# Where two tables are worked out and a mask is built in a two-layer attention and expert kernel

### Which function is being tuned?

```python
# x: 8 batches x 256 rows x 256; 16 heads; 8 experts
x = x + _L0_xattn_ref(_layernorm(x), ctx, ctx, mask, ...)      # masked with an int mask per batch
x = x + _L0_ffn_ref(_layernorm(x), router_w, router_b, we_gate, we_up, we_down)
x = x + _L1_xattn_ref(_layernorm(x), ctx, mask_BxS2, ...)      # keys masked by one row of 8 x 256 flags
x = x + _L1_ffn_ref(_layernorm(x), Wr, W1, W2)                 # one expert per row, with a capacity

# _L0_ffn_ref: each row goes to its two best experts
topk_weights, topk_indices = jax.lax.top_k(x_flat @ router_w + router_b, k=2)
topk_weights = jax.nn.softmax(topk_weights, axis=-1)
# the (row, expert) pairs are sorted by expert
ff_gate = jax.lax.ragged_dot(sorted_tokens, we_gate, group_sizes)
ff_up = jax.lax.ragged_dot(sorted_tokens, we_up, group_sizes)
ff_out = jax.lax.ragged_dot(jax.nn.silu(ff_gate) * ff_up, we_down, group_sizes)
output = jnp.zeros_like(x_flat).at[sorted_token_idx].add(ff_out * sorted_weights[:, None])
```

### What was edited?

VectorE's second table, one chain at tile 8 of the loop before, is done in four pieces at tiles 7, 8, 9 and 10. The rows' places, one chain at tile 19 before, are done in three pieces at tiles 19, 21 and 23, and the weights of the mix follow at tile 25 in place of 21. The operations are the same and so is their order. GpSimd's masking of layer 1's keys moves from behind the last rows of layer 0 into the last iteration of layer 0's attention.

```diff
 (GpSimd, iteration of attention)
                 if layer == 0 and at > 1:
                     list_rows(at - 2)
+                if layer == 0 and not more:
+                    pool.wait_ge(s["valid_in"], 32)
+                    pool.tensor_scalar(neg_row[:, :], ok_row[:, :], 0.0, NEG, ALU.is_equal, ALU.mult).then_inc(s["neg_done"], 1)
...
             list_rows(B - 1)
-            pool.wait_ge(s["valid_in"], 32)
-            pool.tensor_scalar(neg_row[:, :], ok_row[:, :], 0.0, NEG, ALU.is_equal, ALU.mult).then_inc(s["neg_done"], 1)

 (VectorE, tables)
-            def second_table():
-                n = TILES - FULL_TILES
+            def second_counts():
                 dve.wait_ge(s["r0_total"], 2)
                 used_tiles(ps[7][:, 4 * QC * NE:4 * QC * NE + NE], full, TABLE_A)
                 table_link(dve.tensor_tensor(used_n[:, :], used_n[:, :], take_a[:, :], ALU.subtract), TABLE_A + 3)
                 tile_ends(used_n, TABLE_A + 3)
-                tile_places(FULL_TILES, n, used_n, TABLE_A + 5)
+            def second_places():
+                (the first four operations of tile_places)
+            def second_experts():
+                (the last three operations of tile_places)
+            def second_table():
                 (the last five operations, as before)
...
-            def row_places():
+            def row_starts():
                 (four operations of 128x8)
+            def row_limits():
                 (three operations of 128x256)
+            def row_places():
                 (the other four)

 (VectorE, loop over tiles)
+                if j == 7:
+                    second_counts()
                 if j == 8:
+                    second_places()
+                if j == 9:
+                    second_experts()
+                if j == 10:
                     second_table()
                 if j == FULL_TILES + 2:
+                    row_starts()
+                if j == FULL_TILES + 4:
+                    row_limits()
+                if j == FULL_TILES + 6:
                     row_places()
-                if j == FULL_TILES + 4:
+                if j == FULL_TILES + 8:
                     mix_weights()
```

More of the change, by code:

```diff
@@ L1611, in second_table @@
                 tile_ends(used_n, TABLE_A + 3)
-                tile_places(FULL_TILES, n, used_n, TABLE_A + 5)
+            def second_places():
+                n = TILES - FULL_TILES
+                j = tile_j[:, 0:n]
+                table_link(dve.tensor_tensor(past[:, 0:n, :], j.rearrange("p (j o) -> p j o", o=1).broadcast_to([1, n, NE]),
+                                             over_experts(end0[0:1, :]).broadcast_to([1, n, NE]), ALU.is_ge), TABLE_A + 6)
+                table_link(dve.tensor_tensor(past_n[:, 0:n, :], past[:, 0:n, :], over_experts(used_n[0:1, :]).broadcast_to([1, n, NE]), ALU.mult), TABLE_A + 7)
+                table_link(dve.tensor_reduce(tile_f[:, 0, 0:n], past[:, 0:n, :], AX_X, ALU.add), TABLE_A + 8)
+                table_link(dve.tensor_reduce(tile_f[:, 1, 0:n], past_n[:, 0:n, :], AX_X, ALU.add), TABLE_A + 9)
+            def second_experts():
+                n = TILES - FULL_TILES
+                table_link(dve.scalar_tensor_tensor(out=tile_f[:, 2, 0:n], in0=tile_f[:, 0, 0:n], scalar=float(LIST // P), in1=tile_j[:, 0:n],
+                                                    op0=ALU.mult, op1=ALU.add), TABLE_A + 10)
+                table_link(dve.tensor_tensor(tile_f[:, 2, 0:n], tile_f[:, 2, 0:n], tile_f[:, 1, 0:n], ALU.subtract), TABLE_A + 11)
+                table_link(dve.tensor_scalar(tile_e[:, FULL_TILES:], tile_f[:, 0, 0:n], float(NE - 1), None, ALU.min), TABLE_A + 12)
+            def second_table():
+                n = TILES - FULL_TILES
                 table_link(dve.tensor_tensor(past[:, 0:n, :], over_experts(iota8[0:1, :]).broadcast_to([1, n, NE]),
@@ L1619, in second_table @@
                 table_link(dve.tensor_scalar(tile_at[:, FULL_TILES:], tile_f[:, 2, 0:n], float(P), None, ALU.mult), TABLE_B)
-            def row_places():
+            every = [P, TOP_K * T, NE]
+            def row_starts():
                 at = TABLE_B
-                rows, every = TOP_K * T, [P, TOP_K * T, NE]
                 table_link(dve.tensor_tensor(start_b[:, :], end0[:, :], used_n[:, :], ALU.subtract), at + 1)
@@ L1629, in row_places @@
                 table_link(dve.tensor_scalar(limit_a[:, :], take_a[:, :], float(P), None, ALU.mult), at + 4)
+            def row_limits():
+                at = TABLE_B
                 table_link(dve.tensor_tensor(own[:, :, :], over_experts(limit_a[:, :]).broadcast_to(every),
```

### What does the profiler show before the change?

The page is one execution under the profiler, slowest core; times in us unless marked ns, Lnnn a source line. Parts: engine busy times, 40 slices in busy tenths (PEclk is TensorE's granted clock), DMA queues, the critical chain, the costliest instruction groups (busy, mean ns, idle before and its releaser), DMA issues. The chain is left out here.

```text
span 905.1 us, 14367 instructions
## 1 busy us (share of the span) xinstructions
PE 734.3 (81%) x4644; PEld 486.4 (54%) x4644; DVE 559.6 (62%) x1450; ACT 342.7 (38%) x708; POOL 379.2 (42%) x649
## 2 busy tenths in 40 slices
PE   1668899989998897999925777878887955999995
PEld 1434555555554454666612444544454434999995
DVE  1255777778776436353457568888888763646552
ACT  0303345345443432222111236335544452556552
POOL 7731553765663324000066155666654151232232
PEclk9587999999999889999966789999998886999998
DMA  8492745855879322222226342254244133664640
GB/s 267 109 242 43 208 129 180 263 169 162 251 204 365 112 76 82 83 87 89 65 75 160 70 128 75 78 137 119 73 111 127 31 110 108 184 176 126 181 110 7
DMA packets 107979, 121.55 MB, mean 134 GB/s; under 512 B 13660, under 2 KB 94428, under 8 KB 107858
## 3 DMA queue, kind: packets, MB, share of 16 engines
q1 hardware_dynamic: 97810, 106.19, 39.6%
q0 software_dynamic: 6784, 12.33, 5.5%
q10 hardware_dynamic: 3312, 2.11, 0.9%
HBM read 71.87 MB, written 49.45 MB: 134 GB/s over the span
## 5 line engine op out<-in xcount | busy, mean ns | idle before, releaser
L823 ACT ACTIVATE prob<-ps 128x512 f32<-128x512 f32 x256 | 138.5, 595 | 240.5 <-PE ps L1055 142.3
L1350 DVE TENSOR_REDUCE mx<-ps 128x2 f32<-128x512 f32 x256 | 167.1, 686 | 64.2 <-PE ps L1028 41.2
L1025 PE MATMUL ps<-qk 97*128 97x256 bf16 x512 | 107.7, 297 | 29.9 <-DVE mx L1350 20.2
L1052 PE MATMUL ps<-qk 100*128 100x256 bf16 x512 | 96.8, 284 | 14.2 <-DMA qk<-m_parts 9.2
L1069 PE MATMUL ps<-prob,v 128*32 128x256 f32 x1024 | 88.1, 423 | 20.8 <-DVE oT L1378 12.2
L1025 PEld LDWEIGHTS ps<-qk 97*128 97x128 bf16 x512 | 40.2, 102 | 98.3 <-DVE mx L1350 68.3
L1219 PE MATMUL ps<-w_place,prob 128*128 x156 | 76.8, 616 | 1.7 <-ACT prob L907 1.7
L758 POOL DMA_INDIRECT out<-eo,y_slot x24 | 36.4, 1518 | 98.2 <-ACT eo L957 89.2
L616 POOL DMA_INDIRECT xn_all<-y_tiles,y_slot x32 | 31.0, 968 | 104.6 <-DMA y_tiles<-prob 96.1
L1052 PEld LDWEIGHTS ps<-qk 100*128 100x128 bf16 x512 | 49.4, 103 | 45.0 <-issue 16.3
L1307 PE MATMUL ps<-w,hT_high 128*128 128x256 f32 (+1 forms) x384 | 70.3, 283 | 0.0
(11 more groups left out here) (205 smaller groups left out, 1411.5 us busy)
## 6 DMA issues: line engine op xcount, KB each, us to landing
x_lists<-gate SPq DMA_DIRECT2D x16, 1024.0 KB, 9.3
w_raw<-in_w SPq DMA_DIRECT2D x16, 1024.0 KB, 7.0
k_parts<-ks SPq DMA_DIRECT2D x16, 384.0 KB, 2.7
q_parts<-qs SPq DMA_DIRECT2D x16, 384.0 KB, 2.7
qk<-q_parts SPq DMA_DIRECT2D x32, 192.0 KB
qk<-k_parts SPq DMA_DIRECT2D x32, 192.0 KB
prob<-x_lists SPq DMA_DIRECT2D x39, 128.0 KB, 2.0
y_tiles<-prob SPq DMA_DIRECT2D x39, 128.0 KB, 1.7
```

The lines of the kernel that those rows point to most:

```text
L823: ins = act.activation(prob[:, u % 4, 2 * half:2 * half + 2, :], ps[2 * (u % 2) + half][:, :].rearrange("p (h s) -> p h s", h=2), ACT.Exp, ...
L1025: ins = pe.matmul(bank[:, j * S:(j + 1) * S], qk[0:ROW_MASK + 1, b.p, 0, h, c * P:(c + 1) * P], qk[0:ROW_MASK + 1, b.p, 1, h, :], start=(j ...
L1052: ins = pe.matmul(bank[:, j * S:(j + 1) * S], qk[0:ROWS, b.p, 1, h, c * P:(c + 1) * P], qk[0:ROWS, b.p, 0, h, :], start=(j == 0), stop=(la ...
L1350: dve.tensor_reduce(mx[:, c, 2 * pair:2 * pair + 2], mps[k % 2][:, :].rearrange("p (h s) -> p h s", h=2), AX_X, ALU.max).then_inc(s["mx_do ...
```

### What were the times without the change?

| what | value |
|---|---|
| time, median of 3 runs | 915.72 us (907.2 to 923.16) |
| profiled execution: time / span | 906.81 us / 905.1 us |
| TensorE busy | 734.3 us, 81% of the span |
| VectorE busy | 559.6 us, 62% |
| ScalarE busy | 342.7 us, 38% |
| GpSimd busy | 379.2 us, 42% |
| mean granted TensorE clock | 0.903 |

### Did it help?

Faster: a run takes 1.0% less time than it did.

| what | before | changed |
|---|---|---|
| time, median of 20 runs each | 915.89 us (907.2 to 925.99) | 910.73 us (896.12 to 920.11) |
| profiled execution: time / span | 906.81 / 905.1 us | 917.56 / 915.8 us |
| mean granted TensorE clock in it | 0.903 | 0.887 |
| TensorE busy | 734.3 us | 745.2 us |
| VectorE busy | 559.6 us | 567.9 us |

The medians are 5.16 us, or 0.56%, apart. The ratio of the times is 0.9895 with a 95% interval of 0.9861 to 0.9929. It is formed from the runs within 1.5% of each kernel's fastest, and as the changed kernel's times spread wider (12 of its 20 runs lie above that, 5 of 20 before), its 1.05% is more than the medians show; the ratios further down are formed the same way.

What follows compares the result with a forecast made beforehand. TensorE was taken to bound layer 0's expert loop, at 3.02 us a tile. About 7.8 us regained there less 3 us lost in the attention's tail gave 4.8 us gained: 910 us, range 901 to 917.

Steps and rivals of the forecast that it cites:

- sum of 4.8 us gained: Whole kernel: 7.8 us gained in layer 0's expert loop less 3 us put down for the attention's tail.
- nearly all of 7.83 us: Layer 0's expert loop, second table: two tiles take 13.87 us in place of 6.04; nearly all the loss comes back.
- The rows' places, counted as nothing: Layer 0's expert loop: cutting the chain of the rows' places into pieces was counted as no gain.
- getting in each other's way in SBUF: Second table: the 4.21 us subtraction, starting 0.33 us after GpSimd's masking, read as the two engines colliding in SBUF.
- The term for the attention's tail: Layer 0's attention tail: moved masking holds the normalisation, VectorE loses about 2 us; with some slow clock, 3 us lost.
- The slow clock after the wait: Attention's tail: TensorE runs slow for some time after waiting for VectorE; included in the 3 us put down.
- The strongest way to the other side: Attention's tail held for most of the masking's 7.11 us, TensorE slow for longer: about 9 us lost against 7.8, giving 917 us.

### Why was the prediction right, and which term was mis-sized?

The main cause of the measured outcome is that GpSimd's masking holds operations of VectorE, and the change meets this hold twice. In the loop over tiles it takes the hold off the second table. In the kernel before, a subtraction of 128x8 elements lasted 4.21 us there; unheld it lasts 0.17 us. From the fifth gate/up product of layer 0's experts to the first key product of layer 1 the time fell from 116.89 to 108.96 us, by 7.93 us. With the tables left in one chain and only the hold taken away (the masking put behind the second table), it fell to 110.90 us. So 5.99 us came from the hold and 1.94 us from cutting the chains. With the chains cut and the masking left where it was, the hold fell on another operation (4.65 us long) and the stretch took 112.92 us.

In the attention's tail, where the change puts the masking, it holds the first table instead. TensorE's wait there grew from 0.63 us to 6.96, 5.73 and 7.38 us in three executions, so 5.1 to 6.75 us were lost. Moving the masking thus gave back about as much as it gained, and the 1.2 to 2.8 us that are left of the 7.93 us are about what cutting the chains brought.

Point by point:

- The forecast of 910 us (901 to 917; its sum of 4.8 us gained, taken from the 915.7 us before, gives 910.9) and the measured median of 910.73 us agree, and so do the direction and the size: 0.56% lower, within 2%.
- The loop was to give back nearly all of 7.83 us. It gave 7.93 us. The rows' places, counted as nothing, gave 0.38 us: before, two tiles there took 3.30 and 3.12 us in place of 3.02 each; with the change none of them is longer. Two tiles near the table's end, 3.19 and 3.12 us long, take 0.27 us back, so 7.83 + 0.38 - 0.27 = 7.94.
- The 4.21 us were read as VectorE and GpSimd getting in each other's way in SBUF. The runs show that the masking holds the operation, and which operations it holds. Three kinds of operation behave differently beside the same masking of about 7.11 us. Those with two SBUF inputs are held until 4.5 to 4.7 us after it starts. An operation with one SBUF input and a constant (line 1599 of the changed kernel) is held until the masking's end, to within 0.1 us, in all four executions traced with the masking there. Reductions, and operations that read from PSUM, aren't held.
- A rule that fits this is in the Trainium skill, SBUF — State Buffer, section "Who interferes with whom": VectorE and GpSimd share one pair of ports, a VectorE operation with two SBUF inputs contends with GpSimd's reads, one in a 2-port mode (which an operation with a constant can enter) with GpSimd as a whole, and a reduction never. The trace agrees: 4.11 us for the subtraction, 2.57 us for the operation with a constant, 0.22 us for the reduction; in which mode the second one ran, the trace doesn't show.
- The term for the attention's tail was mis-sized: the masking, put there, was to hold one normalisation for about 2 us, and with some slow clock to cost 3 us. It cost 5.1 to 6.75 us. The step took the masking's start against VectorE's chain from the trace before as fixed, and it moves between executions. In the trace before, GpSimd came free 7.2 us ahead of the point where TensorE begins its wait (302.64 against 309.81 us); in the three executions of the changed kernel the masking started 3.3, 4.5 and 2.9 us ahead of that point. So it fell on the first table, where it holds an operation with two SBUF inputs and then one with a constant, together 5.5 to 7.1 us long; the forecast had no term for the second of them. Only in the kernel with the masking moved alone was the normalisation the one held by the moved masking, for 4.25 us. The slow clock after the wait cost nothing more: from those values to the first gate/up product it was 9.10 us before and 9.09 us after.
- The strongest way to the other side, about 9 us lost in the tail and 917 us in all, did not come about; the longest wait seen was 7.38 us, 6.75 us more than before.

What the traces account for is smaller than the medians' difference: 7.93 us less 5.1 to 6.75 us is 1.2 to 2.8 us, against 5.16 us. The rest isn't settled: three executions of the changed kernel whose traces were read took 917.56, 902.93 and 924.65 us, with most of that spread ahead of the tail and behind the loop, and nothing here shows that the remainder belongs to the change. That the forecast met the median so closely is thus in part luck: its sum of 4.8 us had a tail too small, and with the tail as measured it would have come to about 1 to 2.7 us.

Moving the masking was no gain in itself. Alone it left the time where it was (median 915.49 us against 914.68 us before; ratio 0.9962, 0.9912 to 1.0012), and with the pieces alone the kernel was as fast as with both (ratio 0.9884 against 0.9895). Put behind the second table, the masking held no operation in the loop or the tail.

### What carries over to other kernels?

When a tiny VectorE operation takes microseconds, look at what GpSimd is doing beside it before shortening the chain around it. Moving a long GpSimd operation can only move the hold, as it did here: put it where VectorE works from PSUM or reduces, and make it wait for the end of the chain it would meet, since its place in program order alone doesn't fix its place in time. Cutting a chain of waits into pieces between tiles helped by itself, here by about 2 us with nothing held and 4 us with the hold in place, but doesn't protect the pieces from a hold.

### What was not expected of the hardware?

The hold of two-input operations ends well before the masking does: in all six traces that had a hold, the held two-input operation ended between 4.5 and 4.7 us after the masking began, while the masking went on to 7.1 us. After that, two-input operations run at their usual length beside the same masking (0.17 us for the subtraction of line 1598, where it began 4.88 us into the masking). The same page of the Trainium skill, SBUF — State Buffer, section "🔬 SBUF: two separate sides", tells of the pair as held for the whole instruction; for the two-input operations the measurement decides, and here they were let go some 2.5 us early, as if GpSimd were done reading before it was done writing. That last part is a reading, not a measurement.
